# Edge attention: source and destination vectors folded into the head weights

## What was changed

`a1` and `a2` are multiplied into the weights once, on VectorE, right after the first group's layer norm, and summed over each head: `w_both`, 512 x 16. TensorE makes all 16 numbers of a row from the transposed rows, for a whole group at once (four matmuls with 16 output partitions and 512 columns), ahead of the group's first row tile. ScalarE copies the 16 x 512 result to `both_T`. Its first 8 partitions are the source numbers as they are stored; the destination numbers are turned back to rows by TensorE, four small matmuls a group with a slice of the identity, ahead of the group's third row tile. VectorE's per-tile products and sums and the source transposes at the end are gone.

```diff
-        prod = sb("prod", [P, HEADS, HID])
-        src, src_T = sb("src", [P, NT, HEADS]), sb("src_T", [HEADS, N])
+        prod = sb("prod", [P, KT, D])
+        w_both = sb("w_both", [P, KT, 2 * HEADS])
+        both_T = sb("both_T", [2 * HEADS, N])
...
+        psD = scope.enter_context(nc.psum_tensor("h_psD", [P, NT, HEADS], F32))
...
             sp.wait_ge(s_emptied, N // 512)
-            sp.dma_start(src_dram, src_T[:]).then_inc(src_out, 16)
+            sp.dma_start(src_dram, both_T[0:HEADS, :]).then_inc(src_out, 16)
...
-            def parts(i):
-
-                dve.wait_ge(m_emptied, i + 1)
-                for a, dest in ((a1, src), (a2, dst)):
-                    chain(nc.vector.tensor_tensor(prod[:], Wh[:, :, i, :], a[:].rearrange("p (h d) -> p h d", h=HEADS), ALU.mult))
-                    chain(nc.vector.tensor_reduce(dest[:, i, :], prod[:], AX.X, ALU.add))
+            def fold():
+
+                dve.wait_ge(w_in, 48)
+                for n, a in enumerate((a1, a2)):
+                    chain(nc.vector.tensor_tensor(prod[:], w[:], a[:].unsqueeze(1).broadcast_to([P, KT, D]), ALU.mult))
+                    chain(nc.vector.tensor_reduce(w_both[:, :, n * HEADS:(n + 1) * HEADS], prod[:].rearrange("p k (h d) -> p k h d", h=HEADS), AX.X, ALU.add))
+                dve.sem_inc(folded, 1)
...
                 if g == 0:
-                    continue
-                if g == 1:
-                    dve.wait_ge(w_in, 48)
-                for i in range((g - 1) * T, g * T):
-                    parts(i)
-            for i in range((G - 1) * T, NT):
-                parts(i)
-            dve.sem_inc(src_done, 1)
+                    fold()
+            dve.wait_ge(d_filled, NT)
+            chain(nc.vector.tensor_copy(dst[:], psD[:, :, :]))
...
+                act.wait_ge(s_filled, g + 1)
+                nc.scalar.copy(both_T[:, g * 512:(g + 1) * 512], psS[g % 2][:, :]).then_inc(s_emptied, 1)
                 for i in range(g * T, (g + 1) * T):
                     act.wait_ge(m_filled, i + 1)
                     nc.scalar.copy(Wh[:, :, i, :], psM[i % 2][:, :].rearrange("p (h d) -> p h d", h=HEADS)).then_inc(m_emptied, 1)
-            for c in range(N // 512):
-                act.wait_ge(s_filled, c + 1)
-                nc.scalar.copy(src_T[:, c * 512:(c + 1) * 512], psS[c % 2][:, :]).then_inc(s_emptied, 1)
...
                     if i >= 2:
                         pe.wait_ge(m_emptied, i - 1)
+                    if t == 0:
+                        pe.wait_ge(folded, 1)
+                        if g >= 2:
+                            pe.wait_ge(s_emptied, g - 1)
+                        for k in range(KT):
+                            mm = nc.tensor.matmul(psS[g % 2][:, :], w_both[:, k, :], HT[:, k, :], start=(k == 0), stop=(k == KT - 1))
+                        mm.then_inc(s_filled, 1)
+                    if t == 2:
+                        pe.wait_ge(s_emptied, g + 1)
+                        for n in range(g * T, (g + 1) * T):
+                            nc.tensor.matmul(psD[:, n, :], both_T[:, n * P:(n + 1) * P], ident[0:2 * HEADS, HEADS:2 * HEADS],
+                                             start=True, stop=True).then_inc(d_filled, 1)
                     for k in range(KT):
                         mm = nc.tensor.matmul(psM[i % 2][:, :], HT[:, k, t * P:(t + 1) * P], w[:, k, :], start=(k == 0), stop=(k == KT - 1))
                     mm.then_inc(m_filled, 1)
-            pe.wait_ge(src_done, 1)
-            for c in range(N // 512):
-                if c >= 2:
-                    pe.wait_ge(s_emptied, c - 1)
-                for n in range(4):
-                    tr = nc.tensor.transpose(psS[c % 2][:, n * P:(n + 1) * P], src[:, 4 * c + n, :], ident[:])
-                tr.then_inc(s_filled, 1)
```

More of the change, by code:

```diff
@@ L1485, in heads_phase @@
         psM = [scope.enter_context(nc.psum_tensor(f"h_psM{b}", [P, 512], F32)) for b in range(2)]
-        psS = [scope.enter_context(nc.psum_tensor(f"h_psS{b}", [HEADS, 512], F32)) for b in range(2)]
+        psS = [scope.enter_context(nc.psum_tensor(f"h_psS{b}", [2 * HEADS, 512], F32)) for b in range(2)]
+        psD = scope.enter_context(nc.psum_tensor("h_psD", [P, NT, HEADS], F32))
         w_in, x_in, x3_out = sem("w_in"), [sem(f"x_in{g}") for g in range(G)], sem("x3_out")
@@ L1490, in heads_phase @@
         t_filled, t_emptied, m_filled, m_emptied = (sem(n) for n in ("t_filled", "t_emptied", "m_filled", "m_emptied"))
-        src_done, s_filled, s_emptied = sem("src_done"), sem("s_filled"), sem("s_emptied")
+        folded, s_filled, s_emptied, d_filled = sem("folded"), sem("s_filled"), sem("s_emptied"), sem("d_filled")
         top_done, top_spread, bias_done = sem("top_done"), sem("top_spread"), sem("bias_done")
```

## The computation

```python
Wh    = einsum('nf,hfd->hnd', x, W)         # x is relu(layernorm(x3))
e_src = einsum('hnd,hd->hn', Wh, a1)
e_dst = einsum('hnd,hd->hn', Wh, a2)
e     = leaky_relu(e_src[:, :, None] + e_dst[:, None, :], 0.2)
e     = where(adj[None] > 0, e, NEG)
h     = einsum('hnm,hmd->hnd', softmax(e, axis=-1), Wh)
# elu, four dense layers, x added
```

## Baseline

| what | value |
|---|---|
| median time of 3 executions | 2852.89 us |
| the profiled execution's own time | 2855.54 us |
| its span in the profile | 2853.8 us |
| PE busy | 2542.8 us (89%) |
| VectorE (DVE) busy | 2114.7 us (74%) |
| ScalarE (ACT) busy | 1533.2 us (54%) |
| first instruction of the projection phase's VectorE work | 2323.31 us |
| first load of the attention phase issued | 2419.03 us |

### Profiler output for the unedited kernel

One profiled execution on the slowest core, in us unless ns is written; L12 is line 12 of the kernel. 1 busy time (PEld: TensorE's weight loads), 2 busy tenths in 40 slices (PEclk: granted clock), 3 DMA queues, 4 the chain that ended last, 5 costly groups with the idle time before them and its releaser, 6 DMA issues. The chain is left out here.

```text
span 2853.8 us, 22947 instructions
## 1 busy us (share of the span) xinstructions
PE 2542.8 (89%) x7928; PEld 1114.6 (39%) x7928; DVE 2114.7 (74%) x2320; ACT 1533.2 (54%) x2462; POOL 440.2 (15%) x276
## 2 busy tenths in 40 slices
PE   5699899889997999999977599999999947899999
PEld 2244344444443444444433244444444423222224
DVE  4699999999948999999999443233433447889883
ACT  2999999999319999995995111111211212311212
POOL 0142132244102322331651000000000000000000
PEclk9899999999999999999988799999999978999999
DMA  3433211110002332122100411131332351011202
GB/s 127 170 111 115 60 40 35 39 34 30 28 27 84 98 110 87 58 66 82 47 30 15 143 47 57 44 103 59 107 108 81 118 200 63 27 46 45 82 9 81
DMA packets 145514, 207.91 MB, mean 73 GB/s; under 512 B 13961, under 2 KB 88585, under 8 KB 139881
## 3 DMA queue, kind: packets, MB, share of 16 engines
q1 hardware_dynamic: 145392, 206.38, 22.3%
HBM read 160.00 MB, written 46.33 MB: 72 GB/s over the span
## 5 line engine op out<-in xcount | busy, mean ns | idle before, releaser
L586 DVE SCALAR_TENSOR_TENSOR g_junk<-g_prob,g_next_trial 128x2048 uint8<-128x2048 f32 x462 | 1095.7, 2372 | 15.5
L693 ACT ACTIVATE g_junk_act<-g_prob,g_neg_trial 128x2048 uint8<-128x2048 f32 x175 | 350.4, 2002 | 3.2
L689 ACT ACTIVATE g_junk_act<-g_prob,g_neg_trial 128x2048 uint8<-128x2048 f32 x175 | 350.2, 2001 | 2.3
L528 POOL TENSOR_SCALAR g_met_trial<-g_next_trial 128x4 f32<-128x4 f32 (+1 forms) x126 | 172.6, 1370 | 1035.0 <-DVE g_next_trial L592 702.5
L1821 DVE SCALAR_TENSOR_TENSOR e_prob<-e_source,reach,edge 128x2048 f32<-128x2048 f32 (+1 forms) x160 | 298.6, 1920 | 42.3 <-PE e_acc L1852 14.4
L874 PE MATMUL g_psum<-g_B,g_late_room 128*128 128x512 f32 x512 | 242.1, 621 | 31.2 <-ACT g_late_room L631 22.6
L1852 PE MATMUL e_acc<-e_prob,Wh 128*64 128x512 f32 x1024 | 231.6, 602 | 18.3 <-ACT Wh L1741 17.3
L874 PE MATMUL g_psum<-g_X,g_late_room 128*128 128x512 f32 x512 | 238.0, 612 | 8.5 <-ACT g_late_room L631 6.2
L529 POOL TENSOR_SCALAR g_next_trial<-g_next_trial 128x4 f32<-128x4 f32 (+1 forms) x126 | 236.1, 1874 | 9.0
L1217 PE MATMUL t_psO<-V,t_PT 128*128 128x512 f32 x512 | 229.3, 595 | 4.7 <-ACT t_PT L1166 4.7
L1202 PE MATMUL t_psL<-kT,qT 128*128 128x512 f32 x512 | 224.2, 596 | 3.4 <-DVE t_score L1121 2.4
(11 more groups left out here) (196 smaller groups left out, 3132.3 us busy)
## 6 DMA issues: line engine op xcount, KB each, us to landing
g_adj_T<-in_adj_t_dram SPq DMA_DIRECT2D x256, 128.0 KB, 2.3
g_late_room<-in_adj_dram SPq DMA_DIRECT2D x16, 1024.0 KB, 5.1
t_adj_rows<-in_adj_dram SPq DMA_DIRECT2D x16, 1024.0 KB, 7.9
t_adj_T<-in_adj_t_dram SPq DMA_DIRECT2D x16, 1024.0 KB, 5.9
y<-g_late_room SPq DMA_DIRECT2D x32, 256.0 KB, 3.0
g_row_in<-y SPq DMA_DIRECT2D x32, 256.0 KB, 2.9
e_source<-src SPq DMA_DIRECT2D x8, 1024.0 KB, 6.7
g_B<-in_x_dram SPq DMA_DIRECT2D x4, 1024.0 KB, 8.9
```

The source lines that it names most:

```text
L528: nc.gpsimd.tensor_scalar(met_trial[:, k % 2, 0:w], next_trial[:, k % 2, 0:w], hi, None, ALU.mult).then_inc(choices_set, 1)
L586: chain(nc.vector.scalar_tensor_tensor(out=junk[:, :], in0=row, scalar=at[:, m:m + 1], in1=row, op0=ALU.is_ge, op1=ALU.mult, accum_out=mas ...
L689: chain(nc.scalar.activation(junk_act[:, :], row, ACT.Sign, bias=neg_trial[:, :], accum_out=balance[:, :]))
L693: chain(nc.scalar.activation(junk_act[:, :], row, ACT.Relu, bias=neg_trial[:, :], accum_out=excess[:, :]))
```

## On the chip

The kernel needs nearly the same time, 0.42% more.

| | before | after |
|---|---|---|
| median | 2853.34 us (6 executions, 2850.36 to 2856.02) | 2865.01 us (6 executions, 2862.97 to 2868.28) |
| the profiled execution: own time, span | 2855.54, 2853.8 us | 2864.55, 2862.7 us |
| VectorE busy | 2114.7 us | 2080.0 us |
| TensorE busy | 2542.8 us | 2557.1 us |
| projection phase: VectorE's first addition to the attention phase's first load | 95.72 us | 106.60 us |

The ratio is 1.0042, 95% interval [1.0029, 1.0055]: slower by 11.7 us. In the two profiled executions the phase begins 0.7 us earlier after the change and takes 10.9 us more, and what follows its end takes 1.3 us less (433.5 instead of 434.8). So the loss lies in the phase.

A forecast was written before the change was run, and what follows sets the result against it. TensorE was taken to bound the phase after the change: a 4.9 us fold delay, four groups of 21.4 us and the end put the next phase 8.7 us later; with 1 us for the clock, 2862 us, range 2856 to 2868.

The forecast's parts named there:

- The direction and the mechanism: Projection phase: TensorE becomes the bound and added work lies on its path in full; slower by over 0.2%, chance 0.84.
- VectorE set the pace before: Projection phase before the change, from the second group: layer norm plus 16 products and sums of 0.69 us; TensorE waits 3.50 us.
- The joint product: TensorE, each group: four matmuls of 512 columns, eight passes of 0.43 us, 3.4 us whether 16 or 128 output partitions.
- The destination numbers: TensorE, each group: eight short passes to turn them, about 0.13 us each, 1.0 us a group.
- A group: TensorE in the projection phase: one group took 16.99 us before and takes 21.4 us after.
- The delay by the fold: Ahead of the projection: four VectorE operations, 9.3 us in all, start it at 2341.7 instead of 2336.8, 4.9 us later.
- The phase's end: After TensorE's last group: ScalarE's last copy, 0.7 us, then table load, two exponentials and phase change, 2.85 us.
- The store hid: End of the projection phase: the early store of the source numbers hides behind the other work.
- The loss at the lower clock: Projection's start: TensorE's new wait of some 5 us may bring half clock, up to 3 us, counted as 1.
- The forecast way to the other side: TensorE's 16-wide products overlap or cost a quarter; TensorE ends by 2413 us and the kernel takes 2849 us.

The follow-up runs named there:

- run 32: Not a follow-up run: "run" is a verb here; attention-phase matmuls with 32 output partitions run 32 passes of 512 columns in 3.57 us.

## Afterwards

### Why the prediction was right

The main cause of the slowdown is that TensorE's added work was paid in full, and VectorE's removed work had been mostly hidden beside TensorE's. Both engines were nearly full before (61.90 and 63.49 us busy in a stretch of 72), so relieving VectorE gained little before TensorE bound the phase, and on TensorE the change put 4.7 us more in each of four groups, 18.8 us in all, and a wait of 5.2 us ahead of its first, for VectorE to fold the vectors into the weights; 1.4 us more were lost there with TensorE partly at the lower of its two clocks. Taking 46 us of products and sums off VectorE, and the source transposes off the phase's end, gave back only 14.6 us. Leaving out three of every four matmuls of the joint product, 12 in all, took 9.9 us off the phase and brought the kernel back to the time of before (ratio 0.9999); leaving out the fold alone took 6.6 us off the phase. Leaving VectorE's products and sums out of the kernel before made its phase only 9.0 us shorter. The kernel went from 2853.34 to 2865.01 us.

- The direction and the mechanism, that TensorE becomes the bound and what it gets is paid in full, held. That VectorE set the pace before held only in part: TensorE lost 6.6 us to it in the third group, and more behind the last row tile, where it waited 3.70 us ahead of the source transposes. After the change VectorE sat idle for 29.92 us at the end and TensorE's groups followed each other with no wait but those for the transposes' copies that it had before.
- The joint product was put at 3.4 us a group, with 16 output partitions taken to cost as much as 128. It took 3.53 (eight passes), and sixteen passes of the projection at 128 partitions took 7.07, just as much for each. By the Trainium skill, "TensorE: Matmul & The Clock Gate", Part 2, step 3 (FILL), the time of a matmul is that of streaming the moving operand's columns, so the width of the output doesn't enter. The trace agrees with that, but not with the one cycle a column stated there: 0.43 us a pass of 512 float32 columns is two cycles a column at 2.4 GHz.
- The destination numbers were put at 1.0 us a group, from eight transposes of 1.04, and took 0.99. This was read from the trace and not tried by itself.
- A group was forecast at 21.4 us and took 21.70. Of the 0.3 us between them, 1.2 in all, 0.13 are the joint product, which had been put at 3.4 instead of 3.53, and some 0.2 are small gaps where TensorE goes from one kind of matmul to the next, which the sum didn't have.
- The delay by the fold was put at 4.9 us and was 5.2. That VectorE works longer hurt only through this wait: with the joint product moved behind the second row tile, and the fold where it was, the projection began on time and the phase took 101.6 instead of 106.6 us.
- The phase's end was put at 3.55 us from TensorE's last matmul to the next phase, and took 2.72. The term was read from the trace before, where the last 2.85 us of it ran until the late store of the source numbers had landed; with the store 17.2 us ahead of the end, that stretch took 2.08. The store hid, as forecast, but the sum still carried its price.
- The loss at the lower clock was put at 1 us, and it was 1.4. That the size is near is partly luck, as the reason given for it (TensorE's new wait) is not shown. With no such wait, and VectorE's sums left out of the kernel before, the projection's first passes lost 2.5 us. With much the same wait (6.01 us) and a quarter of the joint product they lost 1.8, and there the granted clock did fall from 1.00 to 0.50 during the wait; with the fold left out, and so without the wait, they lost nothing. In the changed kernel it stood at 0.50 before the wait began.
- The forecast way to the other side, a 16-wide product that overlaps or costs a quarter, did not come about: each of the six passes of 512 columns left out in a group saved 0.43 us, the full price.
- The forecast was 2862 us, about 9 above before, with 9.7 in the phase; it is 11.7 in time and 10.9 in the phase. The terms missed by +1.2 (groups), +0.4 (clock), +0.3 (fold) and -0.8 us (end), 1.1 in sum. The 0.8 us between 10.9 in the phase and 11.7 in the medians are within what executions of one kernel differ by (2862.97 to 2868.28 us).

### What to carry to other kernels

When work is moved from one engine to another, what counts on either side is not its length but how long the work that ends last had waited for it: here 46 us of vector work had cost some 11.5 us, while 18.8 us of added TensorE time cost all of it. In this kernel a matmul pass with 16 output partitions took as long as one with 128 (0.43 us at 512 columns), so folding small vectors into a product of its own is dear in a phase bound by TensorE, even though it has hardly any arithmetic. And work done once at a phase's start should stand behind something that doesn't need it: moving TensorE's joint product behind the second row tile gave back 5 of the 10.9 us lost.

Not tried here, but seen in the same trace: in the attention phase, matmuls that make sums with 32 output partitions written in turn to four different quarters of the partitions run 32 passes of 512 columns in 3.57 us, 0.11 us each. The Trainium skill, "TensorE: Matmul & The Clock Gate", Part 3 (Packing small matmuls), says that matmuls in different column groups of the array run concurrently; for those sums the trace agrees. The joint product, whose passes all go to the same 16 partitions, got nothing of it.

### What was not expected of the hardware

The granted clock at the projection's start differed between kernels that had done the same until then, 1.00 in the kernel before and 0.50 in the same kernel without VectorE's sums, worth 2.5 us. A single profile of such a kernel can hold some 2.5 us that aren't the change's. Where TensorE then waits, the clock can also fall back: in the run with a quarter of the joint product it went from 1.00 to 0.50 within a wait of 6.01 us.
